# Fixed windows of 22 destinations in the edge sums of a graph layer, and the attention rows scaled by GpSimd

## The edit

Each block gets a fixed window of 22 destinations, computed from the block's number alone (`first_column`). So PE's columns are constants: no table, no registers. A bank belongs to 102 destinations; where a window crosses a border of a bank, its product is cut in two (`pieces`), and there are no heads to add afterwards. The idle product has 128 columns and is issued once a block, not once a half. There is room for HR = 6 groups. DVE no longer scales the attention's rows: it stops after the reciprocal (`v_ss`), and GpSimd does it in three instructions over 128x1280 elements, ahead of its tables. The test for edges outside their window now looks both ways.

```diff
-HR = 7
+HR = 6
-IDLE = 256
-WX = 11
+IDLE = 128
+WX = 22
-BD = 92
+BD = 512 // NT
+STEP_E = round(EB * N / ((NB - 0.5) * EB) * 2 ** 13)
+SHIFT_E = 16
+BASE_E = STEP_E // 2 - (WX - 1) * 2 ** 12 + SHIFT_E * 2 ** 13
+
+def first_column(b):
+    return max(0, min(N - WX, (b * STEP_E + BASE_E >> 13) - SHIFT_E))
+
+def pieces(c0, c1, step):
+    cuts = [c0] + [c for c in range(step, N, step) if c0 < c < c1] + [c1]
+    return list(zip(cuts[:-1], cuts[1:]))
...
@@ gpsimd
+            e.wait_ge(v_ss, 1)
+            c(e.tensor_tensor(acc[:, :, :], acc[:, :, :], small[:, 740:740 + NT].unsqueeze(2).broadcast_to([128, NT, D]),
+                              ALU.mult))
+            c.wait()
+            c(e.tensor_tensor(acc[:, :, :], acc[:, :, :], gout_b[:, :].unsqueeze(1).broadcast_to([128, NT, D]), ALU.mult))
+            c.wait()
+            e.tensor_tensor(acc[:, :, :], acc[:, :, :], xin[:, :, :], ALU.add).then_inc(acc_ready, 1)
             e.wait_ge(acc_ready, 1)
             c(e.memset(sel, 1.0))
...
@@ scalar
             e.copy(ET[0:EC, 0:512], ps[0:EC, 7, :]).then_inc(E_main, 1)
-            e.wait_ge(E_tail, 1)
-            e.copy(heads, ps[:, 1:7, 0:(WX - 1) * NT].rearrange("p b (d t) -> p b d t", t=NT)).then_inc(heads_ready, 1)
...
-            e.wait_ge(at_ready, AT_V["heads"])
             at_part(1)
...
@@ vector
-            c(e.reciprocal(ss2, ss2))
-            c.wait()
-            for i in range(NT):
-                c(e.scalar_tensor_tensor(out=acc[:, i, :], in0=acc[:, i, :], scalar=ss2[:, i:i + 1], in1=gout_b[:, :],
-                                         op0=ALU.mult, op1=ALU.mult))
-            c.wait()
-            e.tensor_tensor(acc[:, :, :], acc[:, :, :], xin[:, :, :], ALU.add).then_inc(acc_ready, 1)
+            e.reciprocal(ss2, ss2).then_inc(v_ss, 1)
...
             at_part(0)
+            c.wait()
             e.wait_ge(E_main, 1)
-            e.wait_ge(heads_ready, 1)
-            c(e.tensor_tensor(ET[0:EC, E_CUT:512], ET[0:EC, E_CUT:512], ps_flat[0:EC, E_TAIL:E_TAIL + 512 - E_CUT], ALU.add))
-            c.wait()
...
@@ tensor
-            for r in range(2):
-                tr(ps[0:1, 3, r * NB:(r + 1) * NB], tl[:, r:r + 1], NB)
+            tr(ps[0:1, 3, 0:NB], tw[:, 2:3], NB)
...
-                    if b % RU == 0:
-                        at = registers(tab_e[0:1, b:min(b + RU, NB)], mybir.EngineType.PE, TOP_E)
-                    at_w, at_e = within(at[b % RU] & 4095, E_TAIL - JX), within(at[b % RU] >> 12, 4096 - WX)
...
+                    c0, s = first_column(b), b % (HR * EG)
                     for q in range(2 if b < NB - 1 else 1):
-                        s = b % (HR * EG)
-                        mm(ps_flat[:, bass.ds(at_w, JX)], bhot[:, s, :, q], jhot[:, s, :, q], False, False)
-
-                        mm(ps[:, 0, 0:IDLE], zeros_b[:, 0:128], zeros_b[:, 0:IDLE], False, False)
-                        ins = mm(ps_flat[0:EC, bass.ds(at_e, WX)], er[:, 2 * b + q, :], dhot[:, 2 * s + q, :], False, False)
+                        for d0, d1 in pieces(c0, c0 + WX, BD):
+                            o = d0 % BD * NT
+                            mm(ps[:, d0 // BD, o:o + (d1 - d0) * NT], bhot[:, s, :, q],
+                               jhot[:, s, (d0 - c0) * NT:(d1 - c0) * NT, q], False, False)
+                        for d0, d1 in pieces(c0, c0 + WX, 512):
+                            o = 7 * 512 + d0 if d0 < 512 else E_TAIL + d0 - 512
+                            ins = mm(ps_flat[0:EC, o:o + d1 - d0], er[:, 2 * b + q, :],
+                                     dhot[:, 2 * s + q, d0 - c0:d1 - c0], False, False)
+                        if q == 0:
+                            mm(ps[:, 0, 0:IDLE], zeros_b[:, 0:128], zeros_b[:, 0:IDLE], False, False)
                 ins.then_inc(edge_done, 1)
```

More of the change, by code:

```diff
@@ L80 @@
 TOP_PE = (RING - 1) * 4096 + (NW - 1) * D
-TOP_E = 4095 * 4097
 class Chain:
@@ L152, in graph_layer @@
         mkvT = sb("mkvT", [MEM, 2, HID])
-        thr = sb("thr", [NB, 7])
+        w0_i = sb("w0_i", [NB, 2], I32)
+        w0 = sb("w0", [NB, 2])
         lim = sb("lim", [NB, 2])
[L155 to L159, removed]
+        tw = sb("tw", [NB, 3])
         tab_any = sb("tab_any", [1, 1], I32)
@@ L208, in graph_layer @@
         jhot = part16(reg, 10958, EP, BF16, HR * EG, JX, 2)
-        dhot = part(reg, 13310, EP, HR * EG * 2, WX)
+        dhot = part(reg, 10958 + HR * EG * JX, EP, HR * EG * 2, WX)
         raw = part(reg, 25768 + 5376, EP, ED, EG * 2 * DE)
@@ L235, in graph_layer @@
         key_o = part(reg_q, 2992, EP, NB, 2)
+        key_u = part(reg_q, 3158, EP, NB, 2)
         AT = part(reg_q, 0, 128, NT, R)
@@ L244, in graph_layer @@
         c_row = part(reg_q, 8320, 128, R)
-        heads = part(reg_w, 5120, 128, 6, WX - 1, NT)
         xf = part(reg_q, 0, 128, NT, D)
@@ L302, in graph_layer @@
         MADE = {n: i + 1 for i, n in enumerate((
-            "ident", "lhs", "e65", "ones", "thr", "iota", "iota2", "below", "row0", "kk", "ones_b", "zeros_b", "bd",
+            "ident", "lhs", "e65", "ones", "w0", "iota", "iota2", "below", "row0", "kk", "ones_b", "zeros_b", "bd",
             "er_ones", "ids", "row65"))}
@@ L318, in graph_layer @@
         edges_end, w_keys, w_hot, w_done = (sem(n) for n in ("edges_end", "w_keys", "w_hot", "w_done"))
-        E_main, E_tail, E_ready, heads_ready, p_c, c_ready, at_ready, at_ready_s, ET_ones, hc_ready = (sem(n) for n in (
-            "E_main", "E_tail", "E_ready", "heads_ready", "p_c", "c_ready", "at_ready", "at_ready_s", "ET_ones", "hc_ready"))
-        AT_V = {b: n + 1 for n, b in enumerate((0, "heads", 2, 4, 6))}
+        E_main, E_ready, p_c, c_ready, at_ready, at_ready_s, ET_ones, hc_ready = (sem(n) for n in (
+            "E_main", "E_ready", "p_c", "c_ready", "at_ready", "at_ready_s", "ET_ones", "hc_ready"))
+        AT_V = {b: n + 1 for n, b in enumerate((0, 2, 4, 6))}
         AT_S = {b: n + 1 for n, b in enumerate((1, 3, 5))}
@@ L860, in _ @@
             e.reciprocal(small[:, 24:24 + NT], small[:, 16:16 + NT]).then_inc(s16_ready, 1)
+            e.wait_ge(made, MADE["w0"])
+            c(e.tensor_scalar(w0_i[:, 1:2], w0_i[:, 0:1], 13, None, ALU.logical_shift_right))
             e.wait_ge(in_idx, 96)
@@ L866, in _ @@
             c.wait()
+            c(e.tensor_copy(w0[:, 0:1], w0_i[:, 1:2]))
             c(e.tensor_reduce(out=lim[:, 0:1], in_=dst_f, axis=AX.X, op=ALU.min))
@@ L1000, in _ @@
                                          op0=ALU.add, op1=ALU.add))
+                w.wait()
+                w(e.tensor_tensor(key_o, key_o, key_u, ALU.add))
                 w.wait()
@@ L1517, in _ @@
             share_row(0).then_inc(p_c, 1)
-            e.wait_ge(at_ready, AT_V["heads"])
+            e.wait_ge(at_ready, AT_V[0])
             e.wait_ge(ET_ones, 2)
```

64 lines of the change are left out of this document (24 added, 40 removed).

## The program it belongs to

```
xn = layernorm(x)
x  = x + gnn(xn, edges) + attention(xn)
x  = x + ffn(layernorm(x))

gnn: three times   hn = h @ Wn + bn;  m = hn[src] + (e @ We + be)
                   h = relu(layernorm([hn, segment_mean(m, dst)] @ Wc + bc))
attention:         linear attention, 4 heads of 32, then rmsnorm(out @ w_out + b_out) * g_out, plus xn
ffn:               each token walks down a binary tree of 255 nodes (8 levels); at each node on its
                   path a 256x256 matrix is applied, weighted by gelu(|logit|)
```

## Where the time went without the edit

| | |
|---|---|
| time, median of 3 runs | 382.61 us (382.58 to 383.47) |
| the profiled execution's own time | 384.48 us |
| its span, first to last instruction | 382.5 us |
| PE busy | 342.8 us (90%) |
| DVE busy | 234.0 us (61%) |
| ACT busy | 150.4 us (39%) |
| POOL busy | 130.0 us (34%) |

### Its profile

The page is one execution under the profiler, slowest core; times in us unless marked ns, Lnnn a source line. Parts: engine busy times, 40 slices in busy tenths (PEclk is TensorE's granted clock), DMA queues, the critical chain, the costliest instruction groups (busy, mean ns, idle before and its releaser), DMA issues.

```text
span 382.5 us, 9568 instructions
## 1 busy us (share of the span) xinstructions
PE 342.8 (90%) x2756; PEld 251.0 (66%) x2763; DVE 234.0 (61%) x659; ACT 150.4 (39%) x469; POOL 130.0 (34%) x244
## 2 busy tenths in 40 slices
PE   0599999999899999999999999999999999999910
PEld 0457788999688788885745566656666665567800
DVE  0646638940343325076698877779879998468540
ACT  1235546410121504112814366544556665444600
POOL 8200000500000000052580255456656666455536
PEclk9999999999999999998999999999999999999975
DMA  7941104940299930000042679999999999999006
GB/s 216 250 114 47 41 4 121 210 115 7 72 395 383 386 142 0 0 2 0 0 177 100 222 259 388 385 387 386 382 356 390 385 385 386 388 384 335 3 1 67
DMA packets 52456, 79.11 MB, mean 207 GB/s; under 512 B 3307, under 2 KB 19895, under 8 KB 52408
## 3 DMA queue, kind: packets, MB, share of 16 engines
q1 hardware_dynamic: 50458, 76.81, 57.9%
q0 software_dynamic: 720, 0.64, 1.5%
q10 hardware_dynamic: 1230, 1.05, 1.0%
HBM read 77.21 MB, written 1.30 MB: 205 GB/s over the span
## 4 chain that ended last, share of the span: by engine, by line
PE 85%; DVE 4%; DMA 3%; issue 2%; POOL 2%; ACT 1%; SPq 1%; POOLq 1%; DVEq 0%; ACTq 0%
PE ps L1289 83%; PE ps L1292 3%; DMA reg<-in_L_gnn_Wc_dram 3%; POOL out_dram L594 1%; DVE reg L1282 1%; DVE cols L1151 0%; POOLq L105 0%; DVE reg L1145 0%; SPq L399 0%; DVE colp L1157 0%; ACT reg L623 0%; ACT reg_w L632 0%; POOL reg_w L583 0%; DVE acc L973 0%; DVE rank L1142 0%
## 5 line engine op out<-in xcount | busy, mean ns | idle before, releaser
L1289 PE MATMUL ps<-reg 128*64 128x256 f32 (+6 forms) x1397 | 237.8, 310 | 2.7 <-issue 1.0
L1289 PEld LDWEIGHTS ps<-reg 128*64 128x64 f32 (+5 forms) x1399 | 164.0, 143 | 17.2 <-issue 4.5
L1289 PE MATMUL ps<-reg,reg_w 128*64 (+1 forms) x688 | 155.2, 384 | 1.4 <-issue 1.0
L1289 PEld LDWEIGHTS ps<-reg,reg_w 128*64 128x64 f32 (+1 forms) x688 | 94.0, 139 | 50.7 <-issue 6.5
L583 POOL TENSOR_TENSOR reg_w<-reg_w 128x128 f32 x150 | 76.7, 511 | 77.8 <-ACT reg_w L814 58.9
L1237 DVE SCALAR_TENSOR_TENSOR reg_w<-reg_w,nid,reg 128x128 f32 x167 | 62.2, 376 | 24.2 <-PE ps L1289 18.5
L813 ACT COPY reg_w<-ps 64x128 f32<-64x128 f32 x150 | 39.4, 263 | 62.2 <-PE ps L1289 61.6
L1237 DVE SCALAR_TENSOR_TENSOR reg<-reg_w,reg 128x128 f32 x150 | 60.9, 406 | 0.4 <-issue 0.4
L1289 PE MATMUL ps<-zeros_b 128*128 128x256 bf16 (+2 forms) x226 | 53.8, 307 | 1.3 <-ACT reg L701 0.9
L814 ACT COPY reg_w<-ps 64x128 f32<-64x128 f32 x150 | 39.2, 261 | 3.6
L1289 PEld LDWEIGHTS ps<-zeros_b 128*128 128x128 bf16 x231 | 22.4, 98 | 8.3 <-issue 2.6
(11 more groups left out here) (254 smaller groups left out, 294.3 us busy)
## 6 DMA issues: line engine op xcount, KB each, us to landing
reg<-in_L_ffn_w2s_dram SPq DMA_DIRECT2D x127, 512.0 KB, 11.4
reg<-in_edge_attr_dram SPq DMA_DIRECT2D x13, 336.0 KB
reg<-in_L_gnn_Wc_dram SPq DMA_DIRECT2D x3, 512.0 KB, 8.8
reg<-in_L_gnn_Wn_dram SPq DMA_DIRECT2D x3, 256.0 KB, 5.3
reg<-in_x_dram ACTq DMA_DIRECT2D x1, 512.0 KB
out_dram<-acc SPq DMA_DIRECT2D x1, 512.0 KB
reg<-in_edge_attr_dram SPq DMA_DIRECT2D x13, 39.0 KB
reg<-in_L_mix_w_qkv_dram ACTq DMA_DIRECT2D x1, 384.0 KB, 7.2
```

What stands on the lines that cost most here:

```text
L1289: return e.matmul(to, lhsT, rhs, start=start, stop=stop, skip_group_check=True)
```

## Forecast, written ahead of the run

PE's edge products bound the kernel before; afterwards DVE, in turns with GpSimd, would. Savings of 9.4 (edge stage), 0.2 and 0.1, in all 9.7 us off the median 382.6, gave 372.9 us, range 368.0 to 377.5 (0.85).

## Timing with the edit

Change in run time: -2.5%.

The changed kernel takes 373.14 us (median of 4 runs, 372.79 to 374.02), the kernel before 382.6 us beside it. The ratio is 0.9752 with a 95% interval of 0.9728 to 0.9775. On another chip, beside later experiments, it was 0.972 (0.9684 to 0.9756). The forecast was 372.9. In all that follows a time is the median of every run of a kernel, and a ratio that of its faster runs alone, where they fall into two groups.

The account below looks back on a forecast made before the run.

Parts of the forecast that it names:

- What bounds the kernel: Edge stage before the change: PE's own pace, 40.36 us, of which 37.5 are products and 2.9 register reads.
- PE after the change: PE's edge products: 0.296 us a block, 26.4 us in all (25.6 to 29.5), without register reads.
- DVE after the change: DVE's one-hot comparisons in the edge stage: `jhot` 0.75, `dhot` 0.35, `bhot` 0.87, a group 1.97 us.
- GpSimd and the turns: Edge stage: GpSimd's three scaling products, 8.7 us, alternate with DVE's comparisons by whole instructions; stage gives 9.4 us.
- DVE the pace: Edge stage: DVE, in turns with GpSimd, sets the pace to the end, closing at 92.3 us; chance 0.60.
- The rest: Outside the edge products: 0.2 us gained after the edges, 0.1 ahead of them; the whole remainder moves up together.
- (b): Edge stage: no such exclusion between DVE and GpSimd, or GpSimd comes later; PE sets the pace, 368.5 us; chance 0.17.
- (c): GpSimd's scaling: products with a broadcast input take 4.5 us each instead of 2.9, giving 377.7; chance 0.16.
- (d): Downstream of the edges: the gain is lost by a transfer that doesn't move up, 382.6 us; chance 0.03.
- (e): Edge stage: PE's granted clock falls to half at its first stall and stays there, 384.3 us; chance 0.04.

Follow-up runs that it names:

- the bf16 run: Changed kernel with GpSimd's scaling behind the edges, and the edge features and their one-hots kept in bf16: 362.4 us, 0.9436 of the kernel before.
- the doubled dose: Changed kernel with three more 128x1280 products on GpSimd ahead of its tables, changing no result: 389.43 us, 1.0167 of the kernel before.
- experiments 1 and 2: Changed kernel with the attention's rows scaled by DVE again: 373.43 us, 0.9744; changed kernel with GpSimd's products and tables behind the edges: 371.98 us, 0.9721.
- the second profile: Profile of the changed kernel run again, unaltered, on another chip: 372.98 us, 0.972 of the kernel before.
- experiment 2: Changed kernel with GpSimd's three scaling products and its tables moved behind the edges: 371.98 us, 0.9721 of the kernel before.
- experiment 6: Changed kernel with the idle product as long and frequent as before, 256 columns in each half: 385.14 us, 1.005 of the kernel before.
- experiment 5: Kernel before, with only the scaling of the attention's rows moved from DVE to GpSimd: 382.38 us, 0.9963 of the kernel before.
- 7, 8: Kernel before with its idle product cut to 128 columns: once a block 389.88 us, 1.0143; in each half 393.95 us, 1.0246.

## Afterwards

### Why the prediction was right, and where its steps failed

**What bounds the kernel: right.** PE's products set the stage before, and nearly all of it after. Of the 2.9 us that it gave to the register reads of the kernel before, the six gaps in PE's starts account for 2.3.

**PE after the change: the step that was mis-sized.** "The block is 0.296, between 0.287 and 0.334" measured 0.351, outside its own bounds; "Sum 26.4 us (25.6 to 29.5)" measured 30.61, 1.1 above its top. Of the 0.055 a block, 0.038 is the second pass ahead of the idle product, taken at 0.022 and measured at 0.060. That was its upper bound, and I chose the wrong row for the middle; the lower one, 0.013, stands on no row. The rest are small: 0.036 for 0.029 twice, 0.052 for 0.048 twice, and 0.055 for 0.060 once. The reason behind it was wrong as well. I read the 0.060 as the load of 128 columns of `bhot`. The cut products, where one `bhot` product follows another, show 0.026 for the same load, and the bf16 run shows 0.026 behind the features. It is the place behind a float32 pass that costs 0.060, whatever comes next: bf16 counts, the idle product, or the other part of a cut feature product. It stands behind the first pass too, unless a longer product ahead has hidden part of it. So the prediction's "features, 22 columns in each pass, still under the load, 0.029" was a reading of a row in which the idle product of 256 columns did the hiding. What in the engine makes it so no run here shows. A cut of the counts cost 0.034, not 0.041 to 0.053; a cut feature product cost 0.12, not 0.058.

The Trainium skill, TensorE: Matmul & The Clock Gate, section Weight-path perf modes, says that weights load fast when there are 128 of them and they are not float32. By that rule `bhot` loads as quickly as the zeros; the trace agrees (at most 0.026 for 128 bf16 columns, behind bf16).

**DVE after the change: right.** `jhot` 0.76, `dhot` 0.34, `bhot` 0.87 apart, a group 1.97.

**GpSimd and the turns: the mechanism right, its price wrong.** It is shown by the products' and comparisons' times and by the doubled dose. Groups 6, 7 and 8 were ready at 70.7, 75.4 and 79.1 (forecast 71.5, 77.3, 80.9), group 13 at 88.8 (90.4). I had put a select ahead of group 7 that in fact came after the memset of 0.94. But PE, at 2.15 us a group and not 1.9, wanted them at about 74.0, 76.3 and 78.4. So "DVE the pace" became one stall of 0.87 us, refuted as a pace by experiments 1 and 2. The two errors nearly cancel: PE's products took 4.2 us more, and the turns cost 0.8 us instead of 4.4 (92.1 against 87.7). The closing product came at 92.83, forecast 92.3 with its release. That they do is luck, so 372.9 was right for a reason that was half wrong.

**The rest.** The 0.2 after the edges measured 0.0: "the share row's two passes (0.427 each)" take 0.53 and 0.52, so PE was busy to 105.43 and waited for nothing. The edges began 0.2 earlier, not 0.1, but in profiles of kernels with the same front they began anywhere from 60.0 to 63.4. That the remainder moves up together is right in the end, not on the way. The loads of the tree's matrices start 8.65 us earlier. The 26th, the first behind the path and the sort, is issued 10.3 us earlier; in the second profile, which has the 3.4 us at the low clock, it is 9.2. The last one is issued at 333.5 instead of 342.2, 8.7 us earlier. PE's lead falls from 10.3 to 8.7 us between 309 and 314 us, in gaps whose releaser the profile doesn't name. That the stream of loads sets them is my reading and not shown. The second profile falls there from 9.3 to 8.6 and so has the same span. The profiled spans differ by 10.8 because the first output DMA of GpSimd came 4.6 us after PE's last product instead of 6.6. This comes with the change, with GpSimd's part of it: all nine profiles of kernels in which GpSimd scales the rows have 4.6 to 4.9, and all four in which DVE does have 6.6 or 6.7, with old windows and with new. The prediction had nothing for it. What links the two stays open.

**Rivals.** (b), PE the pace, is what the chain shows for all but the stall, but at 0.351 a block, not at its 368.5. (c) did not come: the products with broadcast inputs took 2.82 and 2.98 us (2.32 and 2.89 behind the edges, in experiment 2), the plain sum 2.89 there. (d) did not come. (e), the clock, did not come here, with a stall of 0.87 us. The clock did fall in the edges of four variants. In two it fell after a stall, as (e) has it, at 382.0 us for the shorter runs of one and 389.4 for the other, where (e) had 384.3. In the old windows it fell without such a stall, or after register reads, which (e) did not have.

**What the change is made of.** In the edge products: fixed windows, their cuts and the idle product's new place, 4 us lost (experiment 6). Idle product from 512 columns a block to 128: 13.5 gained. GpSimd's scaling: nothing on the edges before (experiment 5), 0.8 lost after (1, 2), and the output 2.0 us sooner behind PE's last product. What the new windows do give is that the idle product can be cut at all. With the old ones the clock fell and the register reads came into the open (7, 8). The new ones are both wider and free of registers. Which of the two holds the clock no run separates; windows of 11 at fixed places were not run.

### What to carry to other kernels

- A product that only keeps the engine's clock up is a cost like any other. Try to cut it, and look at the granted clock in the trace of the very kernel, since a like cut cost 5 to 9 us of the total with the old windows and gave some 12 with the new.
- Columns that stream beside a longer cost can be free. Here counts of 110 columns took no longer than counts of 55, since the two float32 passes behind them set the half. But moving a long product away from in front of them took its cover away.
- Work moved to GpSimd takes VectorE's two-input instructions along, by whole instructions. It belongs where VectorE waits for something else, here the convolutions, however idle GpSimd is earlier.
- When the distance between two starts is read as "the load of the next weights", look for the same load behind another product before building on it. Here the cost stood behind each float32 pass.

### What the runs showed of the hardware

- Behind the second pass of a float32 product of 66 weight columns, the next product started 0.060 us later with 11, 22 and even 3 columns streamed, bf16 or float32 alike; behind a bf16 product of 22 columns, 0.026. Behind the first pass it was 0.060 too when the counts product directly ahead had 55 columns or fewer, 0.036 at 110.
- The granted clock fell to 0.50 while the profile shows PE busy without a gap (64.0 us in the kernel before with the idle product once a block). It stayed down for 27 to 55 us each time it fell in the edge stage (27.3, 30.7, 47.8, 54.6), against 3.4 us for each other fall ahead of the kernel's end.
- The same products without idle ones kept full clock over 25.8 us unbroken, and lost it 1.6 us after a stall of 1.68 us.
- Five of six register reads took 0.31 to 0.40 us between long products (one 0.87); two between short ones took 1.07.
